# A transformer layer on eight cores: loads issued earlier, by another engine, and the second feed-forward weight in quarters

**Profiler page.** How to read it: one execution, slowest core, us unless ns; L and a number is a source line. 1 busy time by engine, 2 the same in 40 slices (tenths; PEclk the granted TensorE clock), 3 DMA queues, 4 the chain that set the end, 5 groups by cost and what they waited for, 6 DMA issues and landing times. The chain is left out here.

```text
span 4966.3 us, 48221 instructions; the slowest of 8 cores (4862.7 to 4966.3 us)
## 1 busy us (share of the span) xinstructions
PE 3477.5 (70%) x17600; PEld 1729.1 (35%) x17600; DVE 651.7 (13%) x1330; ACT 979.4 (20%) x1541; POOL 230.0 (5%) x439
## 2 busy tenths in 40 slices
PE   1189999992166574656759999998076868076868
PEld 1134444442143442524434444443032323032323
DVE  3324444000012121121220000000000000000000
ACT  2234444113152442515301111111000000000000
POOL 0100011000000000000010000000100000200000
PEclk9988899996577566575769999999588989588989
DMA  3343346435703104040173333331923232923232
GB/s 115 87 79 64 67 78 119 87 72 165 176 1 115 56 31 140 1 156 15 52 170 72 73 72 72 73 72 50 159 60 93 60 93 60 176 61 93 60 93 64
DMA packets 285050, 421.90 MB, mean 85 GB/s; under 512 B 19216, under 2 KB 168720, under 8 KB 282000
## 3 DMA queue, kind: packets, MB, share of 16 engines
q1 hardware_dynamic: 222400, 300.53, 19.6%
q0 software_dynamic: 62416, 118.29, 15.8%
HBM read 420.85 MB, written 115.34 MB: 108 GB/s over the span
## 5 line engine op out<-in xcount | busy, mean ns | idle before, releaser
L1101 PE MATMUL pool<-w1b,gq 128*128 128x512 bf16 x2048 | 796.2, 389 | 564.9 <-DMA gq<-g_sp 298.8
L961 PE MATMUL pool<-ln2T,w0b 128*128 128x512 bf16 x4096 | 885.5, 379 | 2.0 <-PEq L118 2.0
L335 PE MATMUL pool<-ln1T,wbuf 128*128 128x512 bf16 x3584 | 846.6, 403 | 41.4 <-DMA wbuf<-wq_t 36.5
L1104 PE MATMUL pool<-w1b,gq 128*128 128x512 bf16 x2048 | 795.2, 388 | 0.0
L961 PEld LDWEIGHTS pool<-ln2T,w0b 128*128 128x128 bf16 x4096 | 401.0, 98 | 486.3 <-issue 3.9
L335 PEld LDWEIGHTS pool<-ln1T,wbuf 128*128 128x128 bf16 x3584 | 366.6, 102 | 521.2 <-issue 275.5
L1101 PEld LDWEIGHTS pool<-w1b,gq 128*128 128x128 bf16 x2048 | 204.4, 100 | 830.0 <-issue 601.7
L142 DVE TENSOR_TENSOR obuf<-pool,yh 128x512 f32<-128x512 f32 x64 | 44.3, 691 | 2347.2 <-PE pool L1111 2336.2
L665 PE MATMUL pool<-msk_s,idm_s 128*128 128x128 bf16 (+1 forms) x256 | 89.3, 349 | 366.6 <-DMA qring<-q_sp 244.8
L1104 PEld LDWEIGHTS pool<-w1b,gq 128*128 128x128 bf16 x2048 | 204.0, 100 | 249.9 <-issue 21.2
L168 ACT ACTIVATE gst<-pool,bias_s 128x2048 bf16<-128x2048 f32 x64 | 125.9, 1967 | 745.4 <-PE pool L961 745.4
(11 more groups left out here) (54 smaller groups left out, 1933.2 us busy)
## 6 DMA issues: line engine op xcount, KB each, us to landing
gq<-g_sp SPq DMA_DIRECT2D x128, 512.0 KB, 7.4
w0b<-w_t POOLq DMA_DIRECT2D x128, 256.0 KB, 16.3
g_sp<-gst SPq DMA_DIRECT2D x64, 512.0 KB, 2.6
w1b<-w_t POOLq DMA_DIRECT2D x128, 256.0 KB, 51.4
xb<-x_ctx SPq DMA_DIRECT2D x20, 1024.0 KB, 5.9
wbuf<-wk_t POOLq DMA_DIRECT2D x64, 256.0 KB, 17.3
wbuf<-wv_t POOLq DMA_DIRECT2D x64, 256.0 KB, 18.1
kring<-k_sp SPq DMA_DIRECT2D x64, 256.0 KB, 8.1
```

The source lines that it names most:

```text
L335: ins = tn.matmul(pool[:, slot * 2048 + k * 512: slot * 2048 + (k + 1) * 512], lhs, ln1T[:, roff: roff + 512], start=(i == 0), stop=(i == ...
L961: ins = tn.matmul(pool[:, slot * 2048 + scv * 512: slot * 2048 + (scv + 1) * 512], lhs, ln2T[:, i * TOWN + scv * 512: i * TOWN + (scv + 1) ...
L1101: tn.matmul(pa, lhs, w1b[:, n * 1024: n * 1024 + 512], start=(n == 0), stop=False)
L1104: tn.matmul(pb, lhs, w1b[:, n * 1024 + 512: n * 1024 + 1024], start=(n == 0), stop=False)
```

**Timings so far.**

| what | value |
|---|---|
| time, median of 2 runs | 4991.94 us (4933.46 to 5050.41) |
| time of the profiled execution | 4969.03 us |
| its span, slowest core | 4966.3 us |
| spans of the 8 cores | 4862.7 to 4966.3 us |
| TensorE busy | 3477.5 us (70%), 17600 matmuls |
| DMA queue of SyncE | 300.53 MB, 19.6% of 16 engines |
| DMA queue of GpSimd | 118.29 MB, 15.8% of 16 engines |
| idle of TensorE before matmuls of L1101 | 564.9 us |
| granted TensorE clock, 1700 to 2050 us (attention) | 0.62 |
| granted TensorE clock, 2600 to 3480 us (first feed-forward) | 0.99 |
| granted TensorE clock, 3680 to 4200 us (second feed-forward) | 0.87 |

**Task.**

```python
# x: (2, 8192, 2048) float32
x = x + attn(layernorm(x), Wq, Wk, Wv, Wo)   # 16 heads of 128, rope on q and k,
                                             # window: 512 keys back, softmax
h = layernorm(x).astype(float16)
D = gelu(h @ W0.T + bias0).astype(float16)   # 8192 wide
x = x + (D @ W1.T + bias1).astype(float16)
```

**Change tried.** Three things are moved. The buffers of the projection weights (wbuf) are allocated before the layer norm stage, and their first two loads are issued there. In attention the rings are issued by GpSimd, those of the first block before wo, those of the others as soon as TensorE has done the heads of the block before; TensorE waits for the mask alone before attention, and for wo only before the first output projection. In the last stage w1 is held in quarters of 512 columns with two buffers; the loop over the tiles of g therefore runs four times and not twice, with 64 matmuls of 512 columns to a group of 128 rows; the tiles of g are issued by GpSimd behind the weights in one queue, and PSUM has four slots of 512 columns.

```diff
+            wbuf = [...]      # now allocated ahead of the layer norm stage
+            def emit_wload(g, li):
+                wt, oh = WLOADS[li]
+                ws = sem["sWa" if li % 2 == 0 else "sWb"]
+                for i in range(NI):
+                    g.dma_start(
+                        wbuf[li % 2][:, i * 1024:(i + 1) * 1024],
+                        wt[i * 128:(i + 1) * 128,
+                           oh * 1024:(oh + 1) * 1024]).then_inc(ws, 16)
...
                     @blk.gpsimd
                     def _(g):
                         barrier(g)
+                        emit_wload(g, 0)
+                        emit_wload(g, 1)
...
-                        for li, (wt, oh) in enumerate(WLOADS):
-                            if li >= 2:
-                                g.wait_ge(sem["sPEh"], li - 1)
...
+                        for li in range(2, len(WLOADS)):
+                            g.wait_ge(sem["sPEh"], li - 1)
+                            emit_wload(g, li)
...
                 @blk.gpsimd
                 def _(g):
                     barrier(g)
+                    g.dma_start(msk[:], msk_in).then_inc(sem["sMsk"], 16)
+                    def rings(qb):
+                        for o in range(16):
+                            g.dma_start(kring[:, o * 1024:(o + 1) * 1024], ...
+                        for j in range(8):
+                            g.dma_start(vring[:, j * 2048:(j + 1) * 2048], ...
+                        for o in range(16):
+                            g.dma_start(qring[:, o * 512:(o + 1) * 512], ...
+                    rings(0)
                     for i in range(16):
                         g.dma_start(wo_sb[:, i * 2048:(i + 1) * 2048],
                                     wo_t[i * 128:(i + 1) * 128, :]
                                     ).then_inc(sem["sWo2"], 16)
-                    g.dma_start(msk[:], msk_in).then_inc(sem["sWo2"], 16)
+                    for qb in range(1, NQB):
+                        g.wait_ge(sem["sQbPE"], qb)
+                        rings(qb)
...
                 def _(tn):
                     barrier(tn)
-                    tn.wait_ge(sem["sWo2"], 16 * 17)
+                    tn.wait_ge(sem["sMsk"], 16)
...
                         tn.sem_inc(sem["sQbPE"], 1)
+                        if qb == 0:
+                            tn.wait_ge(sem["sWo2"], 16 * 16)
...
-            w1b = p4.enter_context(nc.sbuf_tensor("w1b", [128, 64 * 1024], BF16))
+            w1q = [p4.enter_context(
+                nc.sbuf_tensor(f"w1q{j}", [128, 64 * 512], BF16))
+                for j in range(2)]
...
+                    gv = g_sp.rearrange("p (n s) -> p n s", s=2048)
+                    for hq4 in range(4):
+                        if hq4 >= 2:
+                            g.wait_ge(sem["sF2"], 16 * (hq4 - 1))
...
                         for n in range(64):
+                            g.dma_start(w1q[hq4 % 2][:, n * 512:(n + 1) * 512],
                                         w1_t[n * 128:(n + 1) * 128,
+                                             hq4 * 512:(hq4 + 1) * 512]
                                         ).then_inc(ws, 16)
                         for sq in range(8):
+                            gqi = hq4 * 8 + sq
                             if gqi >= 2:
+                                g.wait_ge(sem["sF2"], 2 * (gqi - 1))
                             gsem = sem["sGqa" if gqi % 2 == 0 else "sGqb"]
                             for grp in range(8):
...
-                                s.dma_start(dstv[:, grp * 8:(grp + 1) * 8, :],
+                                g.dma_start(dstv[:, grp * 8:(grp + 1) * 8, :],
                                             gsrc).then_inc(gsem, 16)
...
+                                pp = pool[:, (fi % 4) * 512:
+                                          (fi % 4) * 512 + 512]
+                                if fi >= 4:
+                                    tn.wait_ge(sem["sOb"], fi - 3)
                                 for n in range(64):
                                     lhs = gq[gqi % 2][:, n * 256 + s1 * 128:
                                                       n * 256 + (s1 + 1) * 128]
-                                    tn.matmul(pa, lhs,
-                                              w1b[:, n * 1024: n * 1024 + 512],
-                                              start=(n == 0), stop=False)
-                                    tn.matmul(pb, lhs,
-                                              w1b[:, n * 1024 + 512:
-                                                  n * 1024 + 1024],
+                                    tn.matmul(pp, lhs,
+                                              w1q[hq4 % 2][:, n * 512:
+                                                           (n + 1) * 512],
                                               start=(n == 0), stop=False)
```

More of the change, by code:

```diff
@@ L109, in build_nc @@
             "sGqa", "sGqb", "sYha", "sYhb", "sOua", "sOub", "sDv", "sAc", "sB1",
-            "sStgV", "sVta", "sVtb", "sTpV", "sEvV",
+            "sStgV", "sVta", "sVtb", "sTpV", "sEvV", "sMsk",
         ]
@@ L178, in build_nc @@
             sss = pA.enter_context(nc.sbuf_tensor("sss", [128, CTX], F32))
+            wbuf = [pA.enter_context(
+                nc.sbuf_tensor(f"wbuf{j}", [128, 16 * 1024], BF16))
+                for j in range(2)]
[7 more added lines that the diff above has]
+                           oh * 1024:(oh + 1) * 1024]).then_inc(ws, 16)
             p0 = ExitStack()
@@ L279, in _ @@
                         barrier(g)
+                        emit_wload(g, 0)
+                        emit_wload(g, 1)
             p1 = ExitStack()
             with p1:
-                wbuf = [p1.enter_context(
-                    nc.sbuf_tensor(f"wbuf{j}", [128, 16 * 1024], BF16))
-                    for j in range(2)]
                 e1b = [p1.enter_context(nc.sbuf_tensor(f"e1b{j}", [128, 512], F32))
@@ L594, in _ @@
                     for qb in range(NQB):
[L595 to L611, removed]
                         for qc in range(4):
@@ L642, in _ @@
                     barrier(g)
+                    g.dma_start(msk[:], msk_in).then_inc(sem["sMsk"], 16)
+                    def rings(qb):
+                        for o in range(16):
+                            g.dma_start(kring[:, o * 1024:(o + 1) * 1024],
+                                        k_sp[o * 128:(o + 1) * 128,
+                                             qb * 512: qb * 512 + 1024]
+                                        ).then_inc(sem["sRing"], 16)
+                        for j in range(8):
+                            st = qb * 4 + j
+                            g.dma_start(vring[:, j * 2048:(j + 1) * 2048],
+                                        v_sp[st * 128:(st + 1) * 128, :]
+                                        ).then_inc(sem["sRing"], 16)
+                        for o in range(16):
+                            g.dma_start(qring[:, o * 512:(o + 1) * 512],
+                                        q_sp[o * 128:(o + 1) * 128,
+                                             qb * 512:(qb + 1) * 512]
+                                        ).then_inc(sem["sRing"], 16)
+                    rings(0)
                     for i in range(16):
@@ L1008, in build_nc @@
         with p4:
-            w1b = p4.enter_context(nc.sbuf_tensor("w1b", [128, 64 * 1024], BF16))
+            w1q = [p4.enter_context(
+                nc.sbuf_tensor(f"w1q{j}", [128, 64 * 512], BF16))
+                for j in range(2)]
             gq = [p4.enter_context(nc.sbuf_tensor(f"gq{j}", [128, 64 * 256], BF16))
                   for j in range(2)]
-            yh = [p4.enter_context(nc.sbuf_tensor(f"yh{j}", [128, 1024], F32))
+            yh = [p4.enter_context(nc.sbuf_tensor(f"yh{j}", [128, 512], F32))
                   for j in range(2)]
@@ L1023, in _ @@
                     barrier(g)
[L1024 to L1028, removed]
+                    gv = g_sp.rearrange("p (n s) -> p n s", s=2048)
+                    for hq4 in range(4):
+                        if hq4 >= 2:
+                            g.wait_ge(sem["sF2"], 16 * (hq4 - 1))
+                        g.dma_start(bias1_s[:, (hq4 % 2) * 512:
+                                            (hq4 % 2) * 512 + 512],
+                                    bias1_r[:, hq4 * 512:(hq4 + 1) * 512]
                                     ).then_inc(sem["sB1"], 16)
-                        ws = sem["sWa" if hh == 0 else "sWb"]
+                        ws = sem["sWa" if hq4 % 2 == 0 else "sWb"]
                         for n in range(64):
-                            g.dma_start(w1b[:, n * 1024:(n + 1) * 1024],
+                            g.dma_start(w1q[hq4 % 2][:, n * 512:(n + 1) * 512],
                                         w1_t[n * 128:(n + 1) * 128,
-                                             hh * 1024:(hh + 1) * 1024]
+                                             hq4 * 512:(hq4 + 1) * 512]
```

(66 more changed lines are left out.)

**Forecast.** It took TensorE to set the end, with waits for uncovered loads where the change acts. Savings of about 200 us (attention, first projection) and 250 (last stage) gave 4966 - 450 = 4516, plus 40 for collisions: 4555 us, range 4320 to 4840.

**Outcome.** The edit saved 10.4% of the run time.

The changed kernel took 4487.46 us in the median of 11 runs (4399.32 to 4821.15), the kernel before 5064.87 us in the median of 10 (4894.83 to 5390.48). The ratio is 0.8959 with a 95% interval of 0.8897 to 0.9022, faster by about 10%. In some runs, the profiled one of the kernel before among them, the cores of one die were granted a lower clock, so the ratio goes by the other runs, and stages are compared on core 6 of both kernels, which was not slowed. The changed kernel takes 4401 us by this measure and the kernel before about 4910 (4401 / 0.8959).

A forecast was written before the change was run, and what follows sets the result against it.

The forecast's parts named there:

- the waits for g: Second feed-forward stage: 298.8 us in 14 waits become an excess of some 3.5 us a tile, 110 us in 32 tiles.
- quarters with two buffers: Second feed-forward stage: later w1 quarters load under the last two tiles of the quarter before; 266 us of waits become 205.
- GpSimd's cost of a load of g: Second feed-forward stage: a 1024-row piece takes up to 2.9 us to issue, a tile of eight 23 us, 31 us with landing.
- the forecast's strongest way to a slower kernel: Last stage: GpSimd's cost grows faster, 55 us a tile, 1760 us not 1480; kernel about 5080; chance 0.13 slower by over 2%.
- The start and the boundaries: Second feed-forward stage: waits for w1 of about 70 us at the start and 45 at each of three boundaries, 205 in all.
- Attention and the first projection: Ring loads run under the output projection, weight loads under the layer norm; together about 200 us saved.
- the three later waits: Attention: ring loads of some 49 us a block fit under 58 us of output projection; about 148 us of waits nearly vanish.
- the first fall by 40: Attention: the first wait for the rings, no longer shared with wo, falls by some 40 us.
- the projection give 30: First projection: weights load under the layer norm, so about 30 us of a 36.5 us wait come back.
- 40 us back for collisions: Whole kernel: 40 us added to 4516 us for transfers that now collide.
- The base: Whole kernel: the time before the change, 4966 us, from which the forecast subtracted 450 us.
- faster matmuls: Second feed-forward stage: the forecast kept 4096 matmuls at 216 ns each, so multiplying stays about 885 us.

**Why the prediction was right, and which terms were off.**

**The main cause.** The kernel became about 510 us faster (ratio 0.8959) chiefly because the loads of the g tiles no longer stand behind the stores of the tile before in SyncE's queue. The two gq buffers had been there all along, but the load of a tile was issued only when the tile before was finished and stored, so TensorE waited some 20 us for nearly every tile, 282 us in 14 waits on core 6, the core on which the stages of both kernels are compared. With this one order changed, the g tiles (gq) still issued by SyncE, w1 still in halves and nothing else touched, the kernel took about 4565 us, 0.9329 of before (0.9287 to 0.937), and the waits were gone: the last stage took 1173 us in place of 1486, 282 us less in waits for g and 27 us less because the same matmuls took 908 us and not 935. The whole change brought that stage to 1164 us. With GpSimd issuing the same loads in the same halves the ratio was 0.9319: the engine of issue makes no difference that these runs can see. Outside this stage attention gave 117 us and the first projection 31. The Trainium skill, "DMA: Bandwidth & Descriptors", section "Issuing engines are not separate DMA queues", says that transfers started by different engines run on the same 16 DMA engines and that another engine saves only the time of issue; the pair 0.9329 and 0.9319 agrees.

The forecast had the direction and the place right, waits for g and w1 in the last stage that fall, but it shared them out otherwise: of 250 us it gave 189 to the waits for g (299 to 110) and 61 to those for w1 (266 to 205). It weighed the length of a g load against the matmuls of a tile and did not name what decides whether the two overlap at all, the place of the load in its queue.

**That quarters with two buffers would pay: a small term.** With only the last stage changed the span was 4541.2 us, and with w1 left in halves and only the g loads moved to GpSimd 4565.9, so quarters gave 25 us, not 61: the waits at a change of weights, 264 us for two halves, became 239 us at the start and at three boundaries. Quarters with the g loads in the old place in SyncE's queue were even slower than the kernel before, 1.04 (1.0339 to 1.046): 28 tile loads then lie open at 21 us each, three more, beside the load of a weight quarter, at about 70.

**GpSimd's cost of a load of g: over-sized threefold.** From 504 ns for one row and 808 ns for 128 the forecast drew a slope and put a load of 1024 pieces at up to 2.9 us, a tile of eight at 23 us and its landing at 31 us, 3.5 us more than the 27.6 us of its matmuls, 110 us in all. The issue takes 0.88 us, a tile 7.0 us, and beside the starts of the quarters there is only one wait, of 3.8 us. In the queue of GpSimd (POOL) in the changed kernel (start us, us, line, what, then idle time before it and what ended it) a tile is issued every 28.5 us, and what GpSimd waits for is TensorE (PE) having freed a buffer:

```profile
3442.40 6.99 POOL L1060 DMA_DIRECT2D gq<-g_sp  x8 [21.48 <-PE pool L1114]
3470.87 7.00 POOL L1060 DMA_DIRECT2D gq<-g_sp  x8 [21.48 <-PE pool L1114]
3499.34 6.99 POOL L1060 DMA_DIRECT2D gq<-g_sp  x8 [21.47 <-PE pool L1114]
```

The 304 ns between the two rows were not the price of 127 rows; the 128-row load of w0b in the kernel before took 606 ns, and the forecast took the dearest.

```profile
L938 POOL DMA_DIRECT2D w0b<-w_t x112 | 59.2, 606 | 674.8 <-PE pool L961 614.1 <-DVEq L930 60.7
```

With that cost falls the forecast's strongest way to a slower kernel, in which each tile would take 55 us.

**The start and the boundaries: near.** For the waits that weights cause the forecast had 70 us at the start and 45 at each of three boundaries, 205 in all; measured were 83.7 at the start, 53.5, 49.9 and 47.9 at the boundaries, with the small one of 3.8, 238.9 in all. At a boundary the weight quarter and two tiles of g want the DMA engines within two tiles' time. From 3540 to 3600 us the DMA engines are full, and TensorE is starved (windows of core 6: from and to, length, then busy us and count of PE, PEld, DVE, ACT, POOL, then granted clock, share of the DMA engines, GB/s; a share above 1 is read as full):

```profile
3540.00:3600.00 60.00, 15.74 (x72) 6.71 (x70) 1.38 (x2) 0.00 (x0) 10.09 (x13) 0.65 1.07 174
3600.00:3640.00 40.00, 30.74 (x132) 13.21 (x133) 0.75 (x2) 0.00 (x0) 4.66 (x6) 0.84 0.56 153
3640.00:3789.00 149.00, 149.00 (x682) 65.72 (x681) 7.55 (x11) 0.00 (x0) 41.45 (x48) 1.00 0.66 183
```

Most of such a wait is for the weights, the end of it for g. The 64 weight loads were issued by 3540 us and none took over 55.2 us to land, so they lay there by about 3595 us; the last pieces of the g tile, which stand behind them in GpSimd's queue, were issued at 3596 and TensorE started at 3609, about 14 of the 53.5 us later (an estimate from these four times). That spreading the quarter over the eight tiles, or putting the g tile ahead of it, would take these waits away is argued, not tried.

**Attention and the first projection: 200 us forecast, 148 found.** The forecast let the three later waits for kring, vring and qring (the rings) vanish, 148 us, the first fall by 40, and the projection give 30; it put these 218 us at about 200. The wait for the rings went that way (236.4 us on core 6 to one of 51.0), and the projection stage gave 31 us. But attention as a whole gave 117 us, and 118 with its part of the change done alone. The step that failed is that a wait taken away is a gain in full, 185 us here. In the changed kernel TensorE's waits for VectorE in the output projection rise from 13.8 to 39.0 us, another 16.5 us for VectorE come at the first score matmuls of three blocks, those for ScalarE go from 121.7 to 136.4, and the same matmuls take 718.3 us and not 708.9: 25 + 17 + 15 + 9 = 66 of the missing 68. Why they rise was not shown: VectorE's own waits for xh, rows of the input that SyncE loads for it, rose from 95.2 to 121.8 us, so transfers that collide with those of the rings are a likely part of it. The forecast had kept 40 us back for collisions, which nearly covers the 52 that are missing.

**The base, and errors that cancel.** The forecast was counted down from 4966 us, the span of the profiled run, while the runs that the ratio compares take about 4910. The forecast 4555 us lay 154 us above the measured 4401: 56 for the base, 72 for the last stage, 40 for collisions kept back on top, less the 52 us that attention and projection fell short, 116 in all. The 72 (322 us gained, not 250) are, to 1 us, 110 too much for GpSimd's cost and 14 for faster matmuls, less 34 for the start and the boundaries and less 19 because the waits before were 546 us on core 6 and not 565. So that the forecast came within 4% is in part luck: terms that were too high and too low met. Some 38 us stay unexplained: the stages were compared on core 6, whose gain is 463 us, while the slowest core gained about 510.

**What to carry to other kernels.**

Here two buffers hid next to nothing, because the load into the free one was issued behind a store that waited for the present tile. Read the queue in order of time, and ask of each load what stands ahead of it: if it is a store of the tile being worked on, move the load of the next tile ahead of it before touching sizes or engines. Weigh a smaller block by what it makes the other operand reload: here quarters doubled the traffic of g for 25 us.

**What the runs showed that was not expected.**

Issuing a transfer costs GpSimd nearly the same for 128 rows (means of 0.56 to 0.82 us, by tile) as for 1024 pieces (0.88 us in the median). But GpSimd stood still at every start of a quarter. In its queue in the changed kernel:

```profile
3506.84 33.84 POOL L1046 DMA_DIRECT2D w1q<-w_t  x64
3540.11 5.88 POOL L1060 DMA_DIRECT2D gq<-g_sp  x6
3595.90 7.88 POOL L1060 DMA_DIRECT2D gq<-g_sp  x9 [49.91 <-issue]
```

After 64 weight loads and six loads of gq it waited 49.9 us for nothing that the profile names, and so in all four quarters, after the same count, for 24.5 to 49.9 us (and 71.4 us with w1 in halves). A limit on what one queue may have outstanding would explain it, but is not shown: no run varied it.

Waits of TensorE cost more than their own length, and here their number told more than their sum. The same 4160 matmuls of the last stage took 976.8 us with 32 waits, 934.8 with 16 (before), 921.0 with five (after) and 908.5 with two (w1 in halves, g issued by GpSimd). The five waits sum to 239 us and the two to 262. The mean granted clocks of the stage were 0.76, 0.81, 0.90 and 0.89. In the changed kernel the first 64 matmuls behind a long wait took 15.4 to 16.0 us, later ones 13.9.

The same g tiles, in pieces of 512 bytes, took far fewer packets when GpSimd issued them than when SyncE did: although 67 MB more were moved in all, the packets of the whole run fell. It did not decide the time: with the order in SyncE's queue changed alone there were as many packets as before (285050).

```profile
DMA packets 201661, 489.06 MB, mean 111 GB/s; under 512 B 23888, under 2 KB 66896, under 8 KB 198608
```

Before, they were 285050 for 421.90 MB.
